# A ternary feed-forward block with a mixed input: the y chain moved ahead in the order of three engines

### Which function is being tuned?

```python
y = einsum('bct,bcd->bdt', x, weights[cond])          # (128, 32, 256)
def act_quant(v):
    scale = 127 / clip(max(abs(v), axis=-1), EPS)
    return clip(round(v * scale), -128, 127) / scale
def weight_quant(w):
    scale = 1 / clip(mean(abs(w)), EPS)
    return clip(round(w * scale), -1, 1) / scale
h = act_quant(y) @ weight_quant(w1).T                 # w1 is (1024, 256)
g = gelu(h)
out = x + act_quant(g) @ weight_quant(w2).T           # w2 is (256, 1024)
```

### Which lines change?

In the steps with stage 1, VectorE does the copy of the turned y, y_max, h_scale, y_step and y_inv before the result of tile s-4 and the maximum of g, where it did the result and the maximum first. ScalarE rounds y in the even step, behind the copy of the turned g, where it did so in the odd step between gelu and the copy. TensorE turns and mixes y between `up` and `down`, where it did so behind `down`. The last step ahead of ScalarE's loop keeps its old order, written out.

```diff
@@ TensorE: step
                 up(s, k, 2 * i + k // 2)
-                down(s - 4, k)
                 if stage1_n is not None:
                     stage1(i + 1, parity, stage1_n)
+                down(s - 4, k)
                 turn(s - 2, (k - 2) % RING)
@@ VectorE: stage1_step
                 s = QUAD * i + k
+                copy_pair(pair - 1, 1 - n)
+                pair_max(pair, n)
+                pair_h_scale(1 - n)
+                pair_step(pair, n)
+                pair_inv(pair, n)
                 if not isinstance(s, int) or s >= 4:
                     result(s - 4, k)
                 tile_max(s, k)
-                copy_pair(pair - 1, 1 - n)
-                pair_max(pair, n)
                 tile_rec(s, k)
-                pair_step(pair, n)
-                pair_h_scale(1 - n)
-                pair_inv(pair, n)
@@ ScalarE: step
                 gelu(s, k, 2 * i + k // 2)
+                copy_turned(s - 2, (k - 2) % RING)
                 if stage1_n is not None:
                     round_pair(2 * (i + 1) + stage1_n, stage1_n)
-                copy_turned(s - 2, (k - 2) % RING)
@@ ScalarE: ahead of the loop and in it
-            step(0, 3, 1)
+            gelu(3, 3, 1)
+            round_pair(3, 1)
+            copy_turned(1, 1)
             with act.Fori(0, QUADS // 2 - 1) as i:
                 for quad in (2 * i + 1, 2 * i + 2):
                     for k in range(QUAD):
-                        step(quad, k, k // 2 if k % 2 == 1 else None)
+                        step(quad, k, k // 2 if k % 2 == 0 else None)
```

### Where does the old version spend its time?

One profiled execution on the slowest core, in us unless ns is written; L12 is line 12 of the kernel. 1 busy time (PEld: TensorE's weight loads), 2 busy tenths in 40 slices (PEclk: granted clock), 3 DMA queues, 4 the chain that ended last, 5 costly groups with the idle time before them and its releaser, 6 DMA issues.

```text
span 110.9 us, 2543 instructions
## 1 busy us (share of the span) xinstructions
PE 93.7 (84%) x685; PEld 64.2 (58%) x696; DVE 91.8 (83%) x214; ACT 85.8 (77%) x117; POOL 67.6 (61%) x121
## 2 busy tenths in 40 slices
PE   0864996597799999899989998999899996899870
PEld 0422862353676767676666666675757574667650
DVE  5369589999789898988988898989898989799950
ACT  4028389269789899888888979798989888899930
POOL 6578765284755565656474747474747474857860
PEclk9997699999999999999999999999999999999999
DMA  2998365662501712272125313631202020202025
GB/s 18 317 278 258 111 201 189 215 189 55 165 0 33 248 65 59 75 215 93 28 92 192 100 19 98 185 101 17 95 0 95 0 95 0 95 3 95 6 95 189
DMA packets 14427, 12.15 MB, mean 109 GB/s; under 512 B 4308, under 2 KB 13652, under 8 KB 14420
## 3 DMA queue, kind: packets, MB, share of 16 engines
q1 hardware_dynamic: 14020, 11.41, 33.7%
q0 software_dynamic: 400, 0.66, 2.1%
HBM read 7.34 MB, written 4.72 MB: 109 GB/s over the span
## 4 chain that ended last, share of the span: by engine, by line
PE 30%; DVE 23%; ACT 19%; issue 15%; DMA 5%; POOL 4%; SPq 1%; ACTq 0%; DVEq 0%; POOLq 0%
PE o_ps L426 8%; ACT g L757 8%; PE h_ps L388 8%; ACT g_t L764 6%; DVE y_max L550 6%; PE y_ps L368 6%; DVE g_max L574 5%; DMA w_in<-in_w 5%; DVE y_t L569 4%; POOL g_int L307 2%; ACT y_mag L748 2%; PE gt_ps L405 2%; DVE x_all L591 2%; PE yt_ps L346 1%; DVE y_step L555 1%
## 5 line engine op out<-in xcount | busy, mean ns | idle before, releaser
L574 DVE TENSOR_REDUCE g_max<-g 128x1 f32<-128x1024 f32 x31 | 37.6, 1213 | 4.0 <-ACT g L757 3.8
L757 ACT ACTIVATE g<-h_ps,h_scale 128x1024 f32<-128x1024 f32 x31 | 34.6, 1117 | 3.4 <-PE h_ps L388 3.4
L307 POOL TENSOR_SCALAR g_int<-g,g_inv 128x1024 int8<-128x1024 f32 x31 | 34.7, 1118 | 2.8
L764 ACT ACTIVATE g_t<-gt_ps 128x1024 bf16<-128x1024 int8 x30 | 30.7, 1024 | 3.4 <-PE gt_ps L405 3.4
L426 PE MATMUL o_ps<-w_t,g_t 128*128 128x256 bf16 x224 | 29.1, 273 | 1.9 <-DVE x_all L591 1.8
L388 PE MATMUL h_ps<-w_t,y_t 128*128 128x512 bf16 x113 | 29.3, 379 | 1.6 <-DVE y_t L569 0.8
L426 PEld LDWEIGHTS o_ps<-w_t,g_t 128*128 128x128 bf16 x224 | 21.1, 98 | 13.0 <-issue 4.5
L303 POOL TENSOR_SCALAR g_inv<-g_rec 128x1 f32<-128x1 f32 x31 | 7.7, 248 | 26.9 <-DVE g_rec L583 26.5
L368 PE MATMUL y_ps<-x_all,mix 128*128 (+1 forms) x64 | 18.3, 410 | 1.9 <-ACT mix L778 1.4
L748 ACT ACTIVATE y_mag<-y_ps,y_inv 128x256 f32<-128x256 f32 x32 | 13.4, 470 | 5.1 <-DVE y_inv L560 5.1
L591 DVE SCALAR_TENSOR_TENSOR x_all<-o_ps,o_scale,x_all 128x256 f32 (+1 forms) x28 | 13.5, 484 | 4.4 <-PE o_ps L426 1.5
(11 more groups left out here) (83 smaller groups left out, 72.5 us busy)
## 6 DMA issues: line engine op xcount, KB each, us to landing
out<-x_all SPq DMA_DIRECT2D x15, 256.0 KB, 2.2
x_all<-in_x SPq DMA_DIRECT2D x7, 512.0 KB, 3.8
w_in<-in_w SPq DMA_DIRECT2D x2, 512.0 KB, 4.5
w_in<-in_w SPq DMA_DIRECT2D x4, 256.0 KB, 3.1
x_all<-in_x SPq DMA_DIRECT2D x2, 256.0 KB, 4.8
mix_dram<-mix_samples SPq DMA_DIRECT2D x1, 512.0 KB, 3.4
mix<-mix_dram SPq DMA_DIRECT2D x24, 16.0 KB, 1.7
out<-x_all SPq DMA_DIRECT2D x2, 128.0 KB, 2.0
```

The costliest lines, as they stand in the source:

```text
L307: nc.gpsimd.tensor_scalar(g_int[:, k, :], g[:, k, :], g_inv[:, k:k + 1], 1.0, ALU.mult, ALU.mult).then_inc(g_int_ready, 1)
L574: nc.vector.tensor_reduce(g_max[:, k:k + 1], g[:, k, :], AX.X, ALU.max, apply_absolute_value=True).then_inc(g_max_done, 1)
L757: nc.scalar.activation(g[:, k, :], h_ps[k % 2][:, :], ACT.Gelu_apprx_tanh, scale=h_scale[:, k:k + 1]).then_inc(g_ready, 1)
L764: nc.scalar.activation(g_t[:, k, :], turned[:, 0:H // 2].bitcast(I8), ACT.Copy).then_inc(g_t_ready, 1)
```

### How long did it take before?

| what | value |
|---|---|
| median of 3 runs | 112.41 us (112.2 to 113.35) |
| the profiled execution, its own time | 112.69 us |
| its span in the trace | 110.9 us |
| PE busy | 93.7 us (84%) |
| DVE busy | 91.8 us (83%) |
| ACT busy | 85.8 us (77%) |
| POOL busy | 67.6 us (61%) |
| granted TensorE clock, mean | 0.985 |

### What did the forecast say?

It took the loop's engines as all nearly full, with TensorE alone allowing about 5.14 us a pair. From 112.4 us it subtracted 1.0 us in the loop and added 0.5 us ahead of it: 111.9 us, range 110.2 to 113.8 us.

### Faster or slower?

Run time went up by 3.9%.

The changed kernel takes 117.14 us (median of 4 runs, 116.75 to 117.28), the kernel before 112.59 us (4 runs, 112.2 to 113.35): a ratio of 1.039, with a 95% interval of 1.033 to 1.045. It is slower by about 4.5 us. The profiled execution has a span of 115.5 us against 110.9 us, at the same mean granted clock of 0.985.

What follows compares the result with a forecast made beforehand.

Steps and rivals of the forecast that it cites:

- y_max to `down` ... stays about that: In the loop, the time from y_max to the odd tile's `down` was to stay about 1.83 us in the new order.
- The round of waits: In the loop, the chain from turn of g to `down` was estimated at 10.5 to 10.8 us for two pairs.
- A gain of 0.08 us a pair: In the loop, reordering was to save 0.08 us a pair, 1.0 us over 13 pairs.
- ScalarE no longer stands for y_inv, and its gelu and copies run on: In the loop, the early mix lets y_max start earlier, sparing ScalarE its wait for y_inv; no separate size given.
- About 0.5 us lost ahead of the loop: Ahead of the loop, tile 2's maximum of g comes behind y_max, delaying GpSimd's rounding and the first turn: 0.5 us lost.
- The strongest way to the other side: In the loop, a chain of waits of 5.5 us a pair, giving 114.6 us; slower by over 1% had 0.26.

### Why was the prediction wrong?

The prediction was 111.9 us (110.2 to 113.8); measured were 117.14 us. The main cause of the loss is that VectorE's two tiny operations y_step and h_scale, 128x2 numbers each, were moved. Before, they came right behind g_rec, the reciprocal that GpSimd has to have before it can round the next tile of g. Now they come where GpSimd is rounding g, and in five of ten pairs one of them stood until that was done (it lasted, booked as busy, to the end of the rounding): y_step 1.02 us in place of 0.16 us, h_scale 0.83 us in place of 0.22 us, 3.8 us in all. The result and the next `down` (TensorE's second linear layer for a tile) wait behind them. With y_max, the input of both, put into PSUM and nothing else changed, the changed kernel took 113.01 us, 1.0005 times the kernel before (0.997 to 1.004), so this loss is the whole of it to within the noise; its ten pairs were 3.81 us shorter than those of the changed kernel. The same edit in the kernel before changed nothing (1.0016).

The Trainium skill (SBUF — State Buffer, section "Who interferes with whom") says that VectorE and GpSimd share one pair of SBUF ports, that a tensor_scalar in a two-port mode takes that pair, and that whichever of the two comes second "fully blocks". It names the kinds of operands as well (VectorE: DVE Perf Modes, section "Mode 2×_2P"): input and output in SBUF, and an operand in PSUM keeps an operation out of that mode. The traces agree in the five pairs with a stand: each ended within 0.03 us of the end of GpSimd's rounding, and all were gone with the input in PSUM. In the other five y_step ran in 0.16 us, though GpSimd's rounding is recorded as begun 0.07 or 0.08 us before it; why is open (see the last section).

Point by point:

- "y_max to `down` ... stays about that", 1.83 us: this is the step that failed. It took the durations of y_step and h_scale from the old order, as if they belonged to the operations. It was 2.71 us in the pairs where y_step stood, 2.46 to 2.47 us where h_scale did, and 1.82 to 1.83 us in the others; with y_max in PSUM it was 66.48 - 64.62 = 1.86 us, as forecast, and 1.82 to 1.86 us in each of the ten pairs.
- The round of waits (from g turned by TensorE through ScalarE and VectorE to the result and the next `down`) of 10.5 to 10.8 us for two pairs, 5.25 to 5.4 us each: near in size. Without the stands a pair took 5.43 us, just above the upper end; with them 5.81 us. No run tested its path link by link.
- A gain of 0.08 us a pair: not there. Even without the stands a pair took 0.02 us more than the 5.41 us before. The new order leaves the result behind VectorE's work on y (y_max, h_scale, y_step, y_inv), and without the stands `down` still waited for the result for 2.1 us in all from 36 to 97 us, against 1.6 us before.
- "ScalarE no longer stands for y_inv, and its gelu and copies run on": half right. From 36 to 97 us its waits for y_inv fell from 3.8 to 1.9 us, and with y_max in PSUM none is left in the list of waits. But those for the turned g rose from 3.0 to 8.2 us, and were still 7.7 us with y_max in PSUM. The wait moved to the copy of the turned g.
- About 0.5 us lost ahead of the loop, because the maximum of g of tile 2 comes behind y_max: about the right size, but by luck. That maximum did begin later (29.18 in place of 26.04 us), and gelu of tile 4, the first of the loop, began 0.61 us later (30.93 in place of 30.32 us). But ScalarE's copy of the turned w2, ahead of all that was changed, was already 0.61 us late (25.00 in place of 24.39 us), and from it to that gelu both kernels took 5.93 us. What differed ahead of that copy was TensorE's granted clock from 22 to 24 us, 1.00 (the level of 2.4 GHz) before and 0.50 (1.2 GHz) now, as the rows under this list show, the kernel before first; the four matmuls of `up` that began at 21.62 us took 1.89 us, in place of 1.04 us. The kernel before had its stretch at 0.50 from 10 to 13 us, so the means are the same. What the late maximum cost further on was not separated.
- The strongest way to the other side named a longer round of waits, 5.5 us a pair and 114.6 us. The pair did grow, to 5.81 us, but by an operation that stood and not by the order.

```profile
core 0: us, PE busy (x) PEld busy (x) DVE busy (x) ACT busy (x) POOL busy (x), PEclk, DMA share, GB/s
22.00:24.00 2.00, 1.77 (x17) 1.04 (x18) 1.97 (x5) 0.85 (x1) 1.52 (x3) 1.00 0.80 257
22.00:24.00 2.00, 2.00 (x11) 1.14 (x10) 1.70 (x4) 0.45 (x1) 1.80 (x3) 0.50 0.76 248
```

There was a sign of the stands in the trace of the kernel before. Ahead of its loop, GpSimd's g_inv, 0.22 us in the loop, took 1.03 us while VectorE clipped the weights, and ended at 23.31 us, just behind the clip's end at 23.22 us. It is the same pair of engines, with the other one standing.

```profile
22.28 1.03 POOL L303 TENSOR_SCALAR g_inv<-g_rec 128x1 f32<-128x1 f32 x1 [2.30 <-DVE g_rec L583]
```
```profile
22.01 1.21 DVE L617 TENSOR_SCALAR w_mag<-w_mag 128x2048 f32<-128x2048 f32 x1
```

### What carries over to other kernels?

A duration from the trace belongs to an operation in its place, not to the operation alone. Before moving a VectorE operation, look up what GpSimd does at the new place, and in the profile compare the longest with the median of one operation, since a stand is booked as busy time and not as a wait. Where a small operation must sit beside GpSimd's work, putting its input in PSUM took the stand away here. And when three engines' orders change together, putting one of them back is no clean undo: the changed kernel with VectorE's old order put back took 127.05 us, and the kernel before with VectorE's new order alone took 120.6 us.

### What did the runs show of the hardware that was not expected?

- An operation on two numbers a partition can stand for most of GpSimd's rounding: y_step (128x2) lasted 1.02 us in place of 0.16 us beside a rounding of 1.13 us.
- Not every pair stands. At 61.39 us h_scale began 0.05 us ahead of the rounding, and y_step followed inside it, at 61.52 us, in 0.16 us. Where the rounding and h_scale are recorded as starting together, to 0.01 us, as at 66.96 us, y_step stood; where the rounding began 0.31 us or more ahead of h_scale, as at 55.28 us, h_scale stood. The ten pairs show h_scale standing twice, y_step three times, and neither five times.

```profile
61.39 0.22 DVE L563 TENSOR_SCALAR h_scale<-y_max,w_unit 128x2 f32<-128x2 f32 x1
...
61.44 1.15 POOL L307 TENSOR_SCALAR g_int<-g,g_inv 128x1024 int8<-128x1024 f32 x1
61.52 0.16 DVE L555 TENSOR_SCALAR y_step<-y_max 128x2 f32<-128x2 f32 x1
```

- In the five pairs that passed, the rounding itself took 1.15 us; in the same pairs with y_max in PSUM it took 1.12 us. So GpSimd seems to have given way by some 0.03 us there, which is less than y_step's 0.16 us. Why y_step passed is open: the start of GpSimd's work in the trace is rough, and no run tried it.
